# A second attention layer and the expert-choice router in one block: rows of three batches normalised and transposed beside the last attention passes, the fourth batch tile by tile

## What was changed

The second attention and the expert-choice phase become one block. For batches 0 to 2, ScalarE normalises the finished tiles (Identity with scale and bias, into a ring of four buffers) and TensorE transposes them in chosen steps of the attention loop: one tile in each of the steps 28, 29, 38 to 45, 54 and 55, two in each of 56, 57 and 60 to 63. ScalarE normalises a tile at the end of its list for the step before, and TensorE transposes it at the head of its list for the step, ahead of the scores. The logits of batches 0 and 1 are computed in step 59, those of batch 2 in step 65. The fourth batch goes tile by tile behind its residual addition: statistics on VectorE, the power on GpSimd, normalisation on VectorE, transpose and logits on TensorE. The normalised rows go to DRAM tile by tile, the finished rows of x batch by batch during the loop, and the weights of the first two experts are loaded after the last set-up of the loop. The gathered rows use the memory of the transposed tiles. Parts of the diff (semaphores, memory and functions that only moved are left out):

```diff
-def expert_choice_phase(pr, y_out, xn_dram, w1_in, w2_in, w3_in):
+def attention_and_choice(pr, name, heads, kT, vT, bo_in, choice_constants, y_out, xn_dram, w1_in, w2_in, w3_in):
...
+    TURN_STEPS = ((28, 29, 38, 39, 40, 41, 42, 43), (44, 45, 54, 55, 56, 56, 57, 57), (60, 60, 61, 61, 62, 62, 63, 63))
+    LOGITS_STEP, LAST_LOGITS_STEP = 59, UNITS + 1
+    LAG_TURN, LAG_ROUTE = 6, 7
...
+    RN = 4
+    LAST = UNITS - NT
...
+        for s in range(STEPS):
+            now = {}
+            if s < UNITS and prep_due(s + AHEAD):
+                now["prep"] = numbered(("prep", s + AHEAD), MISC[1:])
+            tiles = [b * NT + t for b in range(B - 1) for t in range(NT) if TURN_STEPS[b][t] == s]
+            now["turns"] = [turn_use(i, MISC[k]) for k, i in enumerate(tiles)]
+            if s % NT in SETUP_STEPS and s // NT + 1 < PASSES:
+                j = SETUP_STEPS.index(s % NT)
+                now["setup"] = numbered(("setup", s // NT + 1, j), MISC if j < KD else MISC[:1])
+            if s == LOGITS_STEP:
+                now["logits"] = numbered(("logits",), MISC[1:])
+            if LAST <= s - LAG_TURN < UNITS:
+                i = (B - 1) * NT + s - LAG_TURN - LAST
+                now["last"] = turn_use(i, MISC[i % 2])
+            uses.append((now, at))
+        SETUPS, TURNED = at, turned
+        turn_order = sorted(turn_number, key=turn_number.get)
...
+        def turns_after(s):
+            return [use[1][1] for use in uses[s + 1][0]["turns"]] if s + 1 < STEPS else []
+        def wait_slot(engine, i):
+            if i >= RN:
+                engine.wait_ge(turn_written, turn_number[i - RN] + 1)
+                engine.wait_ge(rn_sent[i % RN], 16 * (i // RN))
...
+            def rows_out(b):
+                sp.wait_ge(res_done, UNITS if b == B - 1 else (b + 1) * groups * NT)
+                sp.dma_start(y_out[b].rearrange("(t p) d -> p t d", p=P),
+                             pr.x[:, b * NT:(b + 1) * NT, :]).then_inc(x_written, 16)
+            def tile_out(i):
+                if i < (B - 1) * NT:
+                    sp.wait_ge(rn_act, i + 1)
+                else:
+                    sp.wait_ge(rn_dve, i - (B - 1) * NT + 1)
+                sp.dma_start(xn_dram[i * P:i * P + P, :], rn[:, i % RN, :]).then_inc(rn_sent[i % RN], 16)
...
-            for b in range(B):
-                wait_xn(sp, (b + 1) * NT - 1)
-                sp.dma_start(xn_dram[b * S:(b + 1) * S, :].rearrange("(t p) d -> p t d", p=P),
-                             xn[:, b * NT:(b + 1) * NT, :]).then_inc(xn_sent, 16)
-            for b in range(B):
-                sp.dma_start(y_out[b].rearrange("(t p) d -> p t d", p=P),
-                             pr.x[:, b * NT:(b + 1) * NT, :]).then_inc(x_written, 16)
+            for i in turn_order:
+                if i % NT == 0 and i < (B - 1) * NT:
+                    rows_out(i // NT)
+                if i == (B - 2) * NT:
+                    sp.wait_ge(misc_written, SETUPS)
+                    for e in range(2):
+                        load_weights(e)
+                tile_out(i)
+            rows_out(B - 1)
...
+            def turn_tile(n, use, banks, before):
+                i = use[1]
+                if i < (B - 1) * NT:
+                    pe.wait_ge(rn_act, i + 1)
+                else:
+                    pe.wait_ge(rn_dve, i - (B - 1) * NT + 1)
+                reach(pe, misc_free, before[0])
+                reach(pe, turn_copied, before[1])
+                for kd in range(KD):
+                    mm = pe.transpose(pr.bank[banks[0]][:, bass.ts(kd, P)], rn[:, i % RN, bass.ts(kd, P)], pr.ident[:])
+                mm.then_inc(turn_written, 1)
...
+            def first_logits(n, use, banks, before):
+                pe.wait_ge(const_in, 96)
+                pe.wait_ge(turn_copied, turn_number[2 * NT - 1] + 1)
+                reach(pe, misc_free, before[0])
+                for b in range(2):
+                    mm = logits(pr.bank[banks[0]], b)
+                mm.then_inc(turn_written, 1)
...
+            for use in first_preps():
+                misc(*use)
+            for s in range(STEPS):
+                if s < UNITS:
+                    if "prep" in uses[s][0]:
+                        misc(*uses[s][0]["prep"])
+                    for use in uses[s][0]["turns"]:
+                        turn_tile(*use)
+                    scores(s)
+                    if "setup" in uses[s][0]:
+                        misc(*uses[s][0]["setup"])
+                    if "logits" in uses[s][0]:
+                        first_logits(*uses[s][0]["logits"])
+                if LAG_T <= s < UNITS + LAG_T:
+                    probs_transpose(s - LAG_T)
+                if LAG_AV <= s < UNITS + LAG_AV:
+                    attend(s - LAG_AV)
+                if s == LAST_LOGITS_STEP:
+                    pe.wait_ge(turn_copied, turn_number[(B - 1) * NT - 1] + 1)
+                    pe.wait_ge(sub_done, UNITS)
+                    logits(lg_bank, B - 2)
+                if "last" in uses[s][0]:
+                    turn_tile(*uses[s][0]["last"])
+                if LAST <= s - LAG_ROUTE < UNITS:
+                    tile = s - LAG_ROUTE - LAST
+                    if s > LAST_LOGITS_STEP:
+                        ready = [tile] if s > LAST_LOGITS_STEP + 1 else range(tile + 1)
+                        for t in ready:
+                            pe.wait_ge(turn_copied, turn_number[(B - 1) * NT + t] + 1)
+                            logits(lg_bank, B - 1, t).then_inc(logits_done, 1)
...
-            for i in range(B * NT):
-                wait_xn(pe, i)
-                reach(pe, xT_copied, i - TB + 1)
-                for kd in range(KD):
-                    mm = pe.transpose(t_bank[i % TB][:, bass.ts(kd, P)], xn[:, i, bass.ts(kd, P)], pr.ident[:])
-                mm.then_inc(tr_done, 1)
-                if i >= NT and i % NT == 3:
-                    logits(i // NT - 1)
-            logits(B - 1)
...
+            def normalise_row(i):
+                if i % NT == 0:
+                    act.wait_ge(late_shift, i // NT + 1)
+                wait_slot(act, i)
+                act.activation(rn[:, i % RN, :], pr.x[:, i, :], ACT.Identity, scale=pr.rstd[:, i:i + 1],
+                               bias=pr.shift[:, i:i + 1]).then_inc(rn_act, 1)
+            def turn_copy(n, use, banks, before):
+                b, t = divmod(use[1], NT)
+                act.wait_ge(turn_written, n + 1)
+                act.activation(xT[:, b % 2, :, bass.ts(t, P)],
+                               pr.bank[banks[0]][:, 0:D].rearrange("p (k t) -> p k t", k=KD), ACT.Copy).then_inc(turn_copied, 1)
+            def logits_copy(n, use, banks, before):
+                act.wait_ge(const_in, 96)
+                act.wait_ge(turn_written, n + 1)
+                for half in range(NCK):
+                    at = slice(HB * half, HB * half + 2 * E1)
+                    ins = act.activation(lg[at, :], pr.bank[banks[0]][at, :], ACT.Identity, bias=bg[at, 0:1])
+                ins.then_inc(turn_copied, 1)
...
+            for use in first_preps():
+                misc(*use)
+                normalise(act, use[1][1] + 2)
+            for s in range(STEPS):
+                q, t = divmod(s, NT)
+                if s < UNITS:
+                    if "prep" in uses[s][0]:
+                        misc(*uses[s][0]["prep"])
+                    if prep_due(s + AHEAD + 2):
+                        normalise(act, s + AHEAD + 2)
+                    if t < 2 and 0 < q < PASSES - 1:
+                        place_v(act, q + 1, t)
+                    for use in uses[s][0]["turns"]:
+                        turn_copy(*use)
+                    if "setup" in uses[s][0]:
+                        misc(*uses[s][0]["setup"])
+                if LAG_T <= s < UNITS + LAG_T:
+                    probT_copy(s - LAG_T)
+                if s < UNITS:
+                    exp(s)
+                    if "logits" in uses[s][0]:
+                        logits_copy(*uses[s][0]["logits"])
+                if "last" in uses[s][0]:
+                    turn_copy(*uses[s][0]["last"])
+                for i in turns_after(s):
+                    normalise_row(i)
...
-            for i in range(B * NT):
-                b, t = divmod(i, NT)
-                act.wait_ge(tr_done, i + 1)
-                if t == 0:
-                    reach(act, logits_done, b - 1)
-                act.activation(xT[:, b % 2, :, bass.ts(t, P)], t_bank[i % TB][:, 0:D].rearrange("p (k t) -> p k t", k=KD),
-                               ACT.Copy).then_inc(xT_copied, 1)
+            act.wait_ge(av_done, UNITS)
             split_weights(0)
+            act.wait_ge(logits_done, NT)
+            at = slice(2 * E1, 4 * E1)
...
+            def batch_shift(u):
+                b = place(u)[0]
+                dve.wait_ge(rstd_done, b + 1)
+                dve.scalar_tensor_tensor(out=pr.shift[:, bass.ts(b, NT)], in0=pr.mean[:, bass.ts(b, NT)], scalar=-1.0,
```

(267 more changed lines are left out.)

336 lines of the change are left out of this document (278 added, 58 removed).

## The computation

```python
x = x + _L0_xattn_ref(_layernorm(x), ctx_768, ...)      # 8 heads
x = x + _L0_ffn_ref(_layernorm(x), ...)                 # two experts of eight for each batch
x = x + _L1_xattn_ref(_layernorm(x), ctx_768, ...)      # 16 heads of 64, 77 context rows
x = x + _L1_ffn_ref(_layernorm(x), ...)

def _L1_ffn_ref(x, Wg, bg, w1, b1, w2, b2, w3, b3):
    logits = einsum('bsd,de->bse', x, Wg) + bg          # 16 experts
    probs = softmax(logits, axis=-2)                    # over the 1024 rows
    vals, idx = top_k(transpose(probs, (0, 2, 1)), 64)  # each expert picks 64 rows of a batch
    tok = x[bidx, idx]
    h = relu(tok @ w1 + b1); h = relu(h @ w2 + b2); h = h @ w3 + b3
    return zeros.at[bidx, idx].add(h * vals)
```

## The kernel as it stood

| | |
|---|---|
| median of three runs | 1123.03 us |
| profiled execution, its own time | 1124.07 us |
| its span | 1122.3 us |
| TensorE busy | 995.1 us (89%) |
| VectorE busy | 753.5 us (67%) |
| ScalarE busy | 528.2 us (47%) |
| GpSimd busy | 545.2 us (49%) |
| TensorE's granted clock, mean | 0.941 of full speed |

### Its profile

One profiled execution on the slowest core, in us unless ns is written; L12 is line 12 of the kernel. 1 busy time (PEld: TensorE's weight loads), 2 busy tenths in 40 slices (PEclk: granted clock), 3 DMA queues, 4 the chain that ended last, 5 costly groups with the idle time before them and its releaser, 6 DMA issues. The chain is left out here.

```text
span 1122.3 us, 19535 instructions
## 1 busy us (share of the span) xinstructions
PE 995.1 (89%) x7144; PEld 896.3 (80%) x7144; DVE 753.5 (67%) x1589; ACT 528.2 (47%) x1096; POOL 545.2 (49%) x572
## 2 busy tenths in 40 slices
PE   7899999559999999999999799999999997357783
PEld 5688999437899999999998599999999996157772
DVE  3388888585676676666744577777777776657652
ACT  3465665244333343333322555656656554346661
POOL 1167779692010011002000266776776777468885
PEclk9899999869999999999999799999999998768887
DMA  9000000040220201202200000000000003937764
GB/s 287 2 1 2 1 1 1 2 150 1 76 75 2 75 9 68 75 0 76 75 2 6 3 1 1 1 2 1 1 2 1 1 1 106 306 113 172 177 130 47
DMA packets 49446, 57.68 MB, mean 51 GB/s; under 512 B 5000, under 2 KB 45520, under 8 KB 49360
## 3 DMA queue, kind: packets, MB, share of 16 engines
q1 hardware_dynamic: 43216, 48.15, 13.6%
q0 software_dynamic: 6144, 8.39, 4.5%
HBM read 43.95 MB, written 12.58 MB: 50 GB/s over the span
## 5 line engine op out<-in xcount | busy, mean ns | idle before, releaser
L1058 ACT ACTIVATE f0.hid<-banks,f0.b 128x512 f32<-128x512 f32 x128 | 88.3, 690 | 229.2 <-PE banks L935 226.1
L952 PE MATMUL banks<-f0.w_hi,f0.h_hi 128*128 128x256 f32 x512 | 145.8, 285 | 0.0
L952 PE MATMUL banks<-f0.w_hi,f0.h_lo 128*128 128x256 f32 x512 | 142.5, 278 | 0.0
L952 PE MATMUL banks<-f0.w_lo,f0.h_hi 128*128 128x256 f32 x512 | 142.2, 278 | 0.0
L92 POOL TENSOR_TENSOR wait_carry<-one 128x1 f32<-128x1 f32 x35 | 7.8, 223 | 269.8 <-DVE f0.xn L1124 148.3
L1143 DVE CAST f0.h_hi<-f0.hid 128x512 fp32r<-128x512 f32 x128 | 56.0, 437 | 122.0 <-ACT f0.hid L1058 121.7
L705 POOL TENSOR_TENSOR a1.pT_lo<-a1.pT,a1.pT_hi 128x640 fp32r<-128x640 f32 x64 | 100.4, 1569 | 73.9 <-ACT a1.pT L566 73.9
L935 PE MATMUL banks<-f0.xT_hi,f0.w_hi 128*128 128x512 f32 x256 | 101.2, 395 | 8.5 <-DVE f0.w_lo L1137 8.5
L935 PE MATMUL banks<-f0.xT_hi,f0.w_lo 128*128 128x512 f32 x256 | 101.8, 398 | 0.0
L935 PE MATMUL banks<-f0.xT_lo,f0.w_hi 128*128 128x512 f32 x256 | 101.4, 396 | 0.0
L952 PEld LDWEIGHTS banks<-f0.w_hi,f0.h_hi 128*128 128x128 f32 x512 | 96.3, 188 | 5.3 <-issue 1.1
(11 more groups left out here) (254 smaller groups left out, 3067.7 us busy)
## 6 DMA issues: line engine op xcount, KB each, us to landing
stage<-f_w SPq DMA_DIRECT2D x16, 1024.0 KB, 6.3
stage<-f_w SPq DMA_DIRECT2D x48, 256.0 KB, 3.9
x_res<-x_in SPq DMA_DIRECT2D x4, 1024.0 KB, 11.2
xn_rows<-f1.xn SPq DMA_DIRECT2D x4, 1024.0 KB, 4.9
out<-x_res SPq DMA_DIRECT2D x4, 1024.0 KB, 10.1
stage<-a_wqT SPq DMA_DIRECT2D x1, 1024.0 KB, 5.7
stage<-a_wo SPq DMA_DIRECT2D x1, 1024.0 KB, 8.1
a0.w_next<-a_wk SPq DMA_DIRECT2D x1, 768.0 KB, 8.0
```

The costliest lines, as they stand in the source:

```text
L952: mm = pe.matmul(y_of(i, t), ht[:, i % RING, bass.ts(t, P)], w2_of(wt, j, f), start=(f == 0 and n == 0 and t % 2 == 0), stop=(f == FT - 1 ...
L1058: act.activation(hid[:, i % 2, :], h_bank[i % 2][:], ACT.Gelu, bias=b1[:, j, f:f + 1]).then_inc(gelu_done, 1)
```

## A guess before measuring

TensorE, busy without a gap, was taken to bound the attention loop. From 1123 us, 18 saved in the tail, 10 added by moved work and 17 by waits gave 1132 us, slower, range 1118 to 1141.

## On the chip

Change in run time: +0.99%.

The changed kernel takes 1135.21 us (median of 4, 1134.38 to 1136.08) against 1123.22 us for the kernel before in the same comparison: 1.0099 times as long, 95% interval 1.0071 to 1.0128. It is slower by about 12 us.

The account below looks back on a forecast made before the run.

Parts of the forecast that it names:

- The tail behind the attention: From the last residual addition to the biased logits: serial 23.8 us shrink to the last tile's chain, 6 us; 18 us saved.
- The moved work: On TensorE in the attention loop: 48 transposes and two batches of logits add 6.5 + 3.7 = 10 us.
- ScalarE's bias copies: In step 59 of the attention loop: TensorE loses another 1 us to them, counted within the 17 us of waiting.
- The wait: At step heads TensorE waits for ScalarE's normalisation, 0.87 us each: one-tile steps 10.4 us, two-tile 6, bias copies 1; 17 us.
- The choice, the gathers and the experts stay as they are: Behind the attention and logits: choice, gathers and experts were claimed unchanged, with no term in the sum.
- The sum: Whole kernel: 1123 - 18 + 10 + 17 = 1132 us, slower; chance of slower 0.72.
- The strongest way to the other side: Attention loop: normalisation ready in time or lag made up within a step, only moved work counts, 1115 us; faster 0.22.

## Review

### Why the prediction was right, and where its terms were off

**The main cause.** The change made the kernel 12 us slower because TensorE, which bounds the attention loop, waits in 18 steps at the head of its list for a tile that ScalarE normalises only at the end of its list for the step before. With the normalisation issued one step earlier and nothing else changed, the kernel took 1113.5 us instead of 1135.2, and those waits (18.2 us in the profile) were gone; 2.3 us of waiting at the same transposes, for other copies of ScalarE, were left. The attention loop had grown by 35.6 us, and 21.3 us of that went with this one edit; the 14.3 us that are left for the moved work are less than the 18.2 us that the change saves behind the loop. So it is the order, not the moved work, that turned the change from faster to slower: with the order mended it is 1.0% faster than the kernel before, where it had been 1.0% slower.

**The tail behind the attention: 24 us become 6, a saving of 18.** This step was right. From the end of the last residual addition to the first maximum of the choice the kernel before took 24.6 us and the changed one 6.4 us, 18.2 less.

**The moved work costs TensorE 10 us.** Right in kind, but 4 us too small. The prediction took 0.27 us for the two transposes of a tile from the kernel before; without the waits a one-tile step grew by 0.19 to 0.24 us. The logits of two batches were put at 3.7 us, and the step that computes them grew by 3.7. What was missed is in the last pass, the last seven tiles of the attention, which is 7.3 us longer even without those waits, where 2 us for its eight transposed tiles were in the sum: the fourth batch's tiles and the third's logits follow between the last products, and TensorE waits 1.5 us for ScalarE's bias copies (put at 1 us) and 1.2 us for a residual addition. The fourth batch's tiles and the third's logits had been taken to fit into the tail. Moved work and last pass together cost the loop 14.3 us.

**The wait: 0.87 us each time, 17 us in all.** The mechanism was right and the term too small. The edit that takes the waits away gives back 21 us in the loop: 13.8 us in the twelve steps with one tile (put at 10.4), 2.7 us in the first two with two tiles (put at 2.0), and 4.7 us in the last pass. The prediction put the normalisation at 0.3 to 0.4 us, after copies of the same size out of PSUM (the memory that TensorE writes); it takes 0.61 us. The trace of the kernel before had the same kind of operation, with a scale and a bias for each row, in the attention:

```profile
L355 ACT ACTIVATE a1.xn<-x_res,shift,rstd x32: 585/592/620, 623.7 to 875.3; 128x256 f32<-128x256 f32 x32
```

The ScalarE: Activation LUTs page of the Trainium skill, section "What ACT_TABLE_LOAD costs", gives 186 ns plus 0.833 ns for each element of a row, and 93 ns more for each per-partition scale or bias operand: for 256 elements with both, an estimate of 585 ns. The trace agrees, with 584 to 619 ns.

Beside that, a wait in the profile is shorter than the time lost: it is counted from the modelled end of the last matmul, which lasts 0.28 us while the next would have started 0.12 us behind it. In the one-tile steps the recorded waits sum to 11.2 us and their removal gave 13.8 us, 0.22 us more for each: 0.16 us of it is this difference, worked out and not measured apart, and the transposes, whose records are 0.44 us with the wait and 0.38 us without it, make up the other 0.06.

**The choice, the gathers and the experts stay as they are.** This step failed. The choice became 5.0 us shorter (25.3 to 20.4 us from the first maximum to the first gather). Before, the stores of x stood ahead of the weights of experts 2 and 3, so GpSimd split these late, from 981.5 to 988.3 us, and two VectorE operations of the choice were held meanwhile: the second `f1.wide` operation (with the first, which ran just ahead of the splitting, 3.76 us instead of 0.66) and `f1.diff_picked` (2.09 us instead of 0.23). These are 5.0 us. In the changed kernel the rows are stored during the loop and the splitting is done before. With only the loads of these weights moved ahead in the kernel before, the stretch shrank to 20.4 us in the same way, though the loads of the next weights, now late behind the stores, ran beside the first gathers, of which the one on the chain of waits took 6.14 us instead of 2.72, and the kernel as a whole gained about half of the 5 us. The SBUF — State Buffer page of the Trainium skill, section "Who interferes with whom", says that a VectorE instruction with two SBUF inputs, or in a two-port mode, and a GpSimd instruction that reads SBUF lock each other out for a whole instruction. The trace fits for one of the two: `diff_picked` has two SBUF inputs and was held, while the operations just before it, with an input in PSUM, took 0.21 to 0.23 us beside the same GpSimd instruction. `f1.wide` has one tensor as its input, and whether it ran in such a mode is not shown.

**The sum.** 1132 us was predicted and 1135.2 measured. The loop grew by 35.6 us where 27 were expected, and the choice gave 5 us where none were; the two misses partly cancel, so that the time came this close is in part luck. In the trace another 3.2 us went away between the first addition into the result and the end. They are not ascribed to the change: this stretch took 107.3 to 111.3 us in the kernels run here, and 111.3 us in the changed kernel with a fifth buffer, which does the same work there in the same order as the changed kernel with its 108.1 us.

**The strongest way to the other side.** It was that ScalarE would be ready in time, for 1115 us. It did not happen in the change as made; the kernel in which the normalisation stands one step earlier is just that case, and took 1113.5 us. There too the time hides two misses: the moved work cost 14.3 us instead of 10, and the choice gave 5.

### What to carry to other kernels

Work added to a loop in which one engine is busy without a gap costs what it takes on that engine, and besides whatever that engine must wait for: look up in the timeline of one step when the producer's list reaches the new operation and when the bounding engine's list reaches its consumer, and put the producer a whole step further ahead if the first is later. A wait in the chain is worth its length only if nothing else is due at the same time; here 18 us of waits, of which 2.3 us came back under other names, were worth 21, and another of 2.5 us was worth 0.4 us to the bounding engine. When stores or loads change their order, look at what GpSimd does meanwhile beside short VectorE operations on the path, and at what shares the DMA engines with the first gather.

### What the runs showed of the hardware

- A 64 x 128 VectorE operation on SBUF data took 3.5 us instead of 0.3, and one of 128 x 64 with two SBUF inputs 2.09 us instead of 0.23, each beside a GpSimd operation of 128 x 1536 elements (3.4 us); each ended within 0.1 us of its end.
- An indirect gather of 128 rows landed in 2.72 us, and in 6.14 us beside weight loads of 256 KB each, with the DMA engines at a share of 1.04 instead of 0.35.
- TensorE kept its full granted clock (1.00, the 2.4 GHz level) through the changed kernel's loop although it waited about 1 us at most of 18 step boundaries and 2.2 us at one: it was busy 8.40 of 10 us from 940 to 950 us at a granted clock of 1.00. In the execution with five buffers the clock did fall behind the same wait of 2.2 us, to 0.50 (the 1.2 GHz level) from 939 to 942 us, where a matmul of the scores took 0.46 us instead of 0.30; what decides between the two is not shown. In the choice, where TensorE stood nearly idle (0.55 us busy of 10 from 990 to 1000 us), it was 0.50.
